# Reordered matmuls, a full-height bias product and a shorter chain of hand-overs in a fused embedding, attention and feed-forward kernel

**Trace summary.** How to read it: one execution, slowest core, us unless ns; L and a number is a source line. 1 busy time by engine, 2 the same in 40 slices (tenths; PEclk the granted TensorE clock), 3 DMA queues, 4 the chain that set the end, 5 groups by cost and what they waited for, 6 DMA issues and landing times.

```text
span 81.5 us, 1817 instructions; the slowest of 8 cores (79.4 to 81.5 us)
## 1 busy us (share of the span) xinstructions
PE 72.0 (88%) x736; PEld 46.9 (58%) x736; DVE 35.1 (43%) x119; ACT 30.1 (37%) x57; POOL 28.3 (35%) x39
## 2 busy tenths in 40 slices
PE   5799699968997999998999999939998999979870
PEld 5349256534367767474775747707664576966350
DVE  0300359897591479833720313502008866420160
ACT  0700231201623735055056544550435385329400
POOL 7000002100350032099999999960000002780000
PEclk9999999999999999999999999985899999999999
DMA  0999889999501000000000000000000000000003
GB/s 4 179 252 185 76 216 347 339 380 300 225 26 56 4 0 8 0 0 0 0 8 0 0 0 0 8 4 0 0 8 0 0 0 0 0 0 8 0 0 133
DMA packets 2810, 5.64 MB, mean 69 GB/s; under 512 B 457, under 2 KB 1233, under 8 KB 2674
## 3 DMA queue, kind: packets, MB, share of 16 engines
q1 hardware_dynamic: 2464, 5.32, 23.9%
q0 software_dynamic: 48, 0.13, 0.6%
q10 hardware_dynamic: 290, 0.07, 0.5%
HBM read 5.25 MB, written 0.27 MB: 68 GB/s over the span
## 4 chain that ended last, share of the span: by engine, by line
PE 40%; POOL 21%; DVE 16%; issue 12%; ACT 4%; DMA 2%; ACTq 0%; POOLq 0%; DVEq 0%
POOL ksum L378 14%; PE ps L850 5%; PE ps L1090 3%; PE ps L1139 3%; PE ps L792 3%; POOL rs L361 3%; PE ps L796 3%; PE ps L1135 3%; DMA brow<-in_kv_b 2%; PE ps L1058 2%; ACT kphi L465 2%; POOL hbx L384 2%; PE ps L941 2%; PE ps L811 2%; PE ps L974 2%
## 5 line engine op out<-in xcount | busy, mean ns | idle before, releaser
L465 ACT ACTIVATE kphi<-ps 128x1024 f32<-128x1024 f32 (+1 forms) x9 | 9.2, 1028 | 17.5 <-PE ps L946 17.5
L361 POOL TENSOR_TENSOR rs<-vw,mhalf 128x2 f32<-128x2 f32 (+1 forms) x5 | 3.4, 674 | 28.4 <-DVE vw L618 28.4
L850 PE MATMUL ps<-wkv,xT 128*128 128x512 f32 x24 | 11.7, 608 | 0.8 <-DVE wkv L571 0.8
L378 POOL TENSOR_TENSOR ksum<-ksum,kphi 128x1024 f32<-128x1024 f32 (+1 forms) x5 | 11.2, 2230 | 0.6
L642 DVE SCALAR_TENSOR_TENSOR kvt<-ps,sc,bkv 128x512 f32<-128x512 f32 x6 | 4.4, 748 | 6.5 <-PE ps L850 5.4
L411 POOL TENSOR_TENSOR rs<-ve,mhalf 128x1 f32<-128x1 f32 (+1 forms) x3 | 1.7, 560 | 15.0 <-DVE ve L766 15.0
L941 PE MATMUL ps<-orf,ks 32*128 32x128 f32 x128 | 6.3, 316 | 0.6 <-ACT kphi L465 0.6
L850 PEld LDWEIGHTS ps<-wkv,xT 128*128 128x128 f32 x24 | 4.2, 189 | 4.3 <-issue 3.1
L941 PEld LDWEIGHTS ps<-orf,ks 32*128 32x128 f32 x128 | 4.7, 201 | 3.2 <-issue 2.3
L946 PE MATMUL ps<-orfw,ksq 32*128 32x128 f32 x128 | 5.3, 283 | 0.0
L811 PE MATMUL ps<-xT,tokw 128*128 128x256 f32 x16 | 5.2, 454 | 0.0
(11 more groups left out here) (139 smaller groups left out, 124.8 us busy)
## 6 DMA issues: line engine op xcount, KB each, us to landing
restw<-in_rest_w SPq DMA_DIRECT2D x1, 1220.0 KB, 11.2
xT<-in_xcol SPq DMA_DIRECT2D x4, 256.0 KB, 7.9
xh<-in_xrow SPq DMA_DIRECT2D x4, 256.0 KB, 7.7
kvw<-in_kv_w SPq DMA_DIRECT2D x1, 512.0 KB, 6.6
qryw<-in_qry_w SPq DMA_DIRECT2D x1, 384.0 KB, 7.6
outw<-in_out_w SPq DMA_DIRECT2D x1, 384.0 KB, 8.8
out<-res SPq DMA_DIRECT2D x2, 128.0 KB
tokw<-in_tok_w SPq DMA_DIRECT2D x1, 129.5 KB, 2.8
```

The costliest lines, as they stand in the source:

```text
L361: nc.gpsimd.tensor_tensor(rs[:, cols], vw[:, 1, cols], mhalf[:, cols], ALU.pow).then_inc(rstd_ready, 1)
L378: nc.gpsimd.tensor_tensor(ksum[0:r], a, kphi[0:r, slot(g), :, :, 0:P], ALU.add).then_inc(ksum_ready, 2 if before == 1 else 1)
L465: nc.scalar.activation(by_pair, ps[0:r, S_BANK:S_BANK + PPH, 0:KD * P].rearrange("p j (k m) -> p j k m", k=KD), ACT.Exp).then_inc(phi_read ...
L850: ins = nc.tensor.matmul(ps[:, rotation_bank(e), 0:2 * D], halves(xT_chunk(CHUNK_OF[g]))[:, k, tile_cols(g)], w[:, k, :], start=k == 0, st ...
```

**Starting point.**

| what | value |
|---|---|
| time, median of 3 runs | 84.22 us (83.44 to 85.41) |
| the profiled execution's own time | 83.55 us |
| its span, slowest core (core 1) | 81.5 us |
| spans of the other cores | 79.4 to 80.1 us |
| mean granted TensorE clock, core 1 / each of the others | 0.979 / 1.000 |
| TensorE matmuls busy | 72.0 us (88%) |
| VectorE busy | 35.1 us (43%) |
| ScalarE busy | 30.1 us (37%) |
| GpSimd busy | 28.3 us (35%) |
| chain that ended last, by engine | PE 40%, POOL 21%, DVE 16%, issue 12%, ACT 4%, DMA 2% |

**Computes.**

```python
# x: (2, 1, 1024, 256) image tokens; x_txt: (2, 32) ids; D = 256, 16 heads of 16, 64 features, rank 64, FF 1024
h = tanh(x @ W1 + b1); energy = h @ W2 + b2
h = (x * softmax(energy, over the one layer)[..., None]).sum(1)
h = concatenate([h, w[x_txt]], axis=1)                       # 1056 rows
n = layernorm(h)
q, k, v = (split(n @ W.T + b) for W, b in ((Wq, bq), (Wk, bk), (Wv, bv)))
phi(z) = (exp(z @ orf.T / dk**0.25 - |z|^2 / (2 * sqrt(dk))) + 1e-6) / sqrt(64)
kv = phi(k)^T v; ksum = phi(k).sum(over rows)
h = h + ((phi(q) @ kv) / (phi(q) @ ksum)) @ Wo.T + bo
h = h + gelu(layernorm(h) @ U1 @ V1 + b1) @ U2 @ V2 + b2
```

**Patch.**

- **Front.** The filler matmuls ahead of the bias product go from 3 to 11, those after it from 5 to 4, and 2 new ones stand between the hidden layer and the energies of chunk 0. The bias row is held in a 128-partition tile that VectorE clears first, and its product has 128 rows, not 1; ScalarE copies the bias out before the tanh of chunk 0. Only tile 0 uses the weights as loaded; tile 1 uses centred ones. Tile 2 is projected into the bank of the sums, ahead of the turning of tile 0. VectorE centres both halves and takes the statistics of chunk 1 before it scales tile 0.
- **End of the key part.** Tile 8's sums, the mean of U1 and the scores of tile 7 now stand ahead of the first `key_sums`; the second query product stands before the key sums of tile 6.
- **Division.** VectorE's transpose reads each reciprocal spread over 16 columns, in place of a copy by ScalarE that wrote them spread.
- **Tail.** Tile 2's first half of the output projection comes before the second halves of the others; the statistics of tiles 0 and 1 are taken together; the image and the text columns of the low-rank product and of its scale are handled apart.

```diff
...
-RAW_TILES = [0, 1]
+RAW_TILES = [0]
 CHUNK_TILES = [[0, 1], [2, 3], [4, 5], [6, 7]]
...
-ROTATION = [("kv", 0), ("kv", 1), ("kv", 2), ("kv", 3), ("h", 2), ("h", 3), ("kv", 4), ("kv", 5), ("mean", 1), ("txt", 8),
+ROTATION = [("kv", 0), ("kv", 1), ("kv", 3), ("h", 2), ("h", 3), ("kv", 4), ("kv", 5), ("mean", 1), ("txt", 8),
             ("q", 0), ("q", 1), ("kv", 6), ("kv", 7)]
...
-PROJECTED = [e for e in ROTATION if e[0] in ("kv", "txt", "q")]
+PROJECTED = [("kv", 0), ("kv", 1), ("kv", 2), ("kv", 3), ("kv", 4), ("kv", 5), ("txt", 8), ("q", 0), ("q", 1), ("kv", 6), ("kv", 7)]
 READY_OF = {e: i + 1 for i, e in enumerate(PROJECTED)}
...
         tokw = sb("tokw", [P, width(TOK_COLS)])
-        brow = sb("brow", [1, 2 * D])
+        brow = sb("brow", [P, 2 * D])
         kvw = sb("kvw", [P, width(KV_COLS)])
...
         mean_part = sb("mean_part", [P, 2])
-        mean_row = sb("mean_row", [P, 2, 2 * D])
+        mean_row = sb("mean_row", [P, 2 * D])
         wq_sum = sb("wq_sum", [P, D])
...
         qphi = sb("qphi", [P, PAIRS, N2P])
-        den = sb("den", [P, KD, N2P])
         dent = sb("dent", [P, KD, N2P])
...
+        IMG_COLS, TXT_COLS = slice(0, OWN_IMG), slice(OWN_IMG, N2)
+        p_txt, root_txt = ps[:, R_BANK[0], 0:OWN_TXT], ps[:, R_BANK[1], 0:OWN_TXT]
...
         ids_in, idn_in, tok_in, row_in, kv_in, txtb_in, orf_in, out_in, qry_in, rest_in = (sem(n) for n in (
...
         bias_done, bias_ready, mean_done, centred = sem("bias_done"), sem("bias_ready"), sem("mean_done"), sem("centred")
-        orf_ready = sem("orf_ready")
+        orf_ready, row_cleared = sem("orf_ready"), sem("row_cleared")
         wkv_added, wq_added, u1_added = sem("wkv_added"), sem("wq_added"), sem("u1_added")
...
         den_done, num_done, att_ready = sem("den_done"), sem("num_done"), sem("att_ready")
-        rec_ready, spread_ready = sem("rec_ready"), sem("spread_ready")
         wo_done, y_copied, y_turned, y2T_ready = (sem(n) for n in ("wo_done", "y_copied", "y_turned", "y2T_ready"))
...
         def rotation_bank(e):
-            return USE_OF[e] % 2
+            return SUM_BANK if e == ("kv", 2) else USE_OF[e] % 2
...
             sum_k(8)
-            for t in range(TILES2):
-                r = ROWS2[t]
-                pool.wait_ge(var2_ready, t + 1)
-                nc.gpsimd.tensor_tensor(rs2[0:r, t:t + 1], ve2[0:r, t:t + 1], mhalf[0:r, 0:1], ALU.pow).then_inc(rstd2_ready, 1)
+            def rstd2(r, cols, done):
+                pool.wait_ge(var2_ready, done)
+                nc.gpsimd.tensor_tensor(rs2[0:r, cols], ve2[0:r, cols], mhalf[0:r, 0:cols.stop - cols.start], ALU.pow).then_inc(rstd2_ready, 1)
...
+            rstd2(P, slice(0, 2), 1)
+            rstd2(OWN_TXT, slice(2, 3), 2)
             for t in range(TILES2):
...
             act.dma_start(ids[:], ids_in_dram).then_inc(ids_in, 16)
-            act.dma_start(brow[:], kv_b).then_inc(row_in, 16)
+            act.wait_ge(row_cleared, 1)
+            act.dma_start(brow[0:1, :], kv_b).then_inc(row_in, 16)
             act.dma_start(idn[:], ident).then_inc(idn_in, 16)
...
+            spread_bias()
             act.wait_ge(tok_in, 16)
...
             exp_logits(0)
-            spread_bias()
             act.wait_ge(orf_in, 16)
...
-            def spread(hh):
...
-                act.wait_ge(rec_ready, hh + 1)
-                nc.scalar.activation(den[:, hh, :].rearrange("p (n d) -> p n d", d=DK),
-                                     rec[:, hh].rearrange("p n (i o) -> p (n i) o", o=1).to_broadcast([P, 2 * NB, DK]), ACT.Copy).then_inc(spread_ready, 1)
...
             place_sums(0, 1, kvs_den_ready)
             place_sums(1, 0, kvs_num_ready)
-            spread(0)
-            spread(1)
...
             nc.scalar.activation(warm[:, 1:2], warm[:, 0:1], ACT.Gelu_apprx_tanh)
...
+            def copy_p(cols, source, done):
+                act.wait_ge(p_done, done)
+                nc.scalar.activation(p_raw[:, cols], source, ACT.Copy).then_inc(p_copied, 1)
...
             copy_y(0)
             copy_y(1)
+            copy_y(2)
             place_y(0)
-            copy_y(2)
             place_y(1)
             place_y(2)
-            act.wait_ge(p_done, 1)
-            nc.scalar.activation(p_raw[:], ps[:, P_BANK, 0:N2], ACT.Copy).then_inc(p_copied, 1)
+            copy_p(IMG_COLS, ps[:, P_BANK, IMG_COLS], 1)
+            copy_p(TXT_COLS, p_txt, 2)
             act.wait_ge(rest_in, 16)
...
+            nc.vector.memset(brow[:], 0.0).then_inc(row_cleared, 1)
             f, c0, ok, le = (idf[:, i:i + 1] for i in range(4))
...
                 for g in RAW_TILES:
-                    ins = nc.vector.scalar_tensor_tensor(out=mean_row[:, g, :], in0=ps[:, MEAN_BANK, 0:2 * D], scalar=mean_part[:, g:g + 1], in1=bkv[:],
+                    ins = nc.vector.scalar_tensor_tensor(out=mean_row[:], in0=ps[:, MEAN_BANK, 0:2 * D], scalar=mean_part[:, g:g + 1], in1=bkv[:],
                                                          op0=ALU.mult, op1=ALU.add)
...
                     ins = nc.vector.scalar_tensor_tensor(out=kvt[:, g, :], in0=ps[:, bank, 0:2 * D], scalar=sc[:, g:g + 1],
-                                                         in1=mean_row[:, g, :] if g in RAW_TILES else bkv[:], op0=ALU.mult, op1=ALU.add)
+                                                         in1=mean_row[:] if g in RAW_TILES else bkv[:], op0=ALU.mult, op1=ALU.add)
                 elif kind == "q":
...
             centre(0)
+            centre(1)
+            image_statistics(1)
             scaled(0)
             mean_rows()
+            logits(1)
             project(("kv", 0))
-            project(("kv", 1))
-            centre(1)
-            image_statistics(1)
-            logits(1)
             weights(1)
             scales(1)
+            project(("kv", 1))
             scaled(1)
...
                 after(hh)
-                nc.vector.reciprocal(rec[:, hh], dent[:, hh, :].rearrange("p (n i d) -> p n i d", i=2, d=DK)[:, :, :, 0]).then_inc(rec_ready, 1)
+                step(hh, nc.vector.reciprocal(rec[:, hh], dent[:, hh, :].rearrange("p (n i d) -> p n i d", i=2, d=DK)[:, :, :, 0]))
...
             def turn_back(hh):
-                dve.wait_ge(spread_ready, hh + 1)
-                step(hh, nc.vector.transpose(rden[:, hh, :], den[:, hh, :]))
+                after(hh)
+                step(hh, nc.vector.transpose(rden[:, hh, :].rearrange("p (n d) -> p n d", d=DK),
+                                             rec[:, hh].rearrange("p n (i o) -> p (n i) o", o=1).to_broadcast([P, 2 * NB, DK])))
...
             invert(0)
+            turn_back(0)
+            attend(0)
             turn_den(1)
             invert(1)
-            turn_back(0)
-            attend(0)
             turn_back(1)
...
-            def statistics2(t):
-                dve.wait_ge(y_copied, t + 1)
-                then(nc.vector.bn_stats(st2[rows2(t), t, :], y2[rows2(t), t, :]))
-                then(nc.vector.bn_aggr(mv2[rows2(t), t, :], st2[rows2(t), t, :]))
-                nc.vector.tensor_scalar(ve2[rows2(t), t:t + 1], mv2[rows2(t), t, 1:2], NORM_EPS, None, ALU.add).then_inc(var2_ready, 1)
...
-            statistics2(0)
-            statistics2(1)
-            statistics2(2)
...
-            dve.wait_ge(p_copied, 1)
-            dve.wait_ge(root_done, 1)
-            nc.vector.tensor_tensor(pr[:], ps[:, ROOT_BANK, 0:N2], p_raw[:], ALU.mult).then_inc(pr_ready, 1)
+            def statistics2(tiles):
+                r, cols = rows2(tiles[0]), slice(tiles[0], tiles[-1] + 1)
+                for t in tiles:
+                    dve.wait_ge(y_copied, t + 1)
+                    ins = nc.vector.bn_stats(st2[r, t, :], y2[r, t, :])
+                then(ins)
+                for t in tiles:
+                    ins = nc.vector.bn_aggr(mv2[r, t, :], st2[r, t, :])
+                then(ins)
+                nc.vector.tensor_scalar(ve2[r, cols], mv2[r, cols, 1], NORM_EPS, None, ALU.add).then_inc(var2_ready, 1)
...
+            statistics2([0, 1])
+            statistics2([2])
...
+            def scale_p(cols, root, done):
+                dve.wait_ge(p_copied, done)
+                dve.wait_ge(root_done, done)
+                nc.vector.tensor_tensor(pr[:, cols], root, p_raw[:, cols], ALU.mult).then_inc(pr_ready, 1)
...
+            scale_p(IMG_COLS, ps[:, ROOT_BANK, IMG_COLS], 1)
+            scale_p(TXT_COLS, root_txt, 2)
...
                 pe.wait_ge(row_in, 16)
-                nc.tensor.matmul(ps[:, BIAS_BANK, 0:2 * D], ones[0:1, :], brow[0:1, :], start=True, stop=True).then_inc(bias_done, 1)
+                nc.tensor.matmul(ps[:, BIAS_BANK, 0:2 * D], ones[:], brow[:], start=True, stop=True).then_inc(bias_done, 1)
...
-                if USE_OF[e] < 2:
+                if e == ("kv", 2) or USE_OF[e] < 2:
                     return
...
                     else:
-                        pe.wait_ge(centred, KD)
+                        pe.wait_ge(centred, k + 1)
```

(37 more changed lines are left out.)

**Forecast.** TensorE was taken to bound nearly the whole span. Front 0.7, key part 1.4 and tail 0.4 sum to 2.5 us per core, up to 3.7 on the one setting the end; with half the clock's part, 84.2 becomes 81.3 us (79.8 to 83.3).

**Effect.** The kernel now needs 4.4% less time.

| what | before | after |
|---|---|---|
| time, median | 84.22 us (83.44 to 85.41) | 80.34 us (80.04 to 81.69) |
| ratio, 95% interval | | 0.956 (0.947 to 0.965) |
| profiled execution, its span | 83.55, 81.5 us | 80.40, 78.2 us |
| spans of the eight cores | 79.4 to 81.5 us | 76.3 to 78.2 us |
| lowest mean granted clock of a core | 0.979 | 0.997 |

The account below looks back on a forecast made before the run.

Parts of the forecast that it names:

- The way to 85.0 us: Strongest opposing case: front gains nothing, about 1 us of idle won, 1.8 us lost to new half-clock stretch; no own chance.
- Full speed before chunk 0, "about 0.9 us" off: Front: fillers without a gap should have TensorE at full speed before chunk 0's hidden layer, saving about 0.9 us.
- Centred weights for tile 1: "a new wait of about its size": Front: the 0.84 us wait for centred weights goes, but a new one of about its size comes, as tile 1 needs them.
- GpSimd follows the front: GpSimd's later sums, starting from the front's scales, should follow the front's net gain of 0.7 us.
- End of the key part, 1.4 us on every core: End of key part: tile 7's scores, U1 mean and tile 8's sums fill TensorE's wait for GpSimd's sum, saving 1.4 us.
- The clock, 1.2 us where it falls: After the key-part wait: if the granted clock stays full, about 1.2 us more returns on the core where it fell.
- Division nearly nothing: Division: a faster reciprocal buys almost nothing, since the output projection starts right behind other TensorE work.
- tail 0.4 us: Tail, ahead of the up projection: pieces and grouped statistics should take 0.4 us off a chain of hand-overs.

**Why the prediction was right in its direction and time, and mis-sized the front.**

The prediction was 81.3 us, and 80.34 us was measured. The main cause of the gain is the new start, with which TensorE reaches full speed early on every core. Put alone into the kernel before, the start (more fillers, a 128-row bias product) brought the time to 0.970 of it, 2.5 us. Taken out of the changed kernel it cost some 2 us (0.979 in place of 0.956). The forecast came within 1 us partly by luck: it gave the front too little and the key part too much, and its sum is off, since 84.2 less 2.5 and half of 1.2 is 81.1 us. In the mean of the eight cores the span fell by 2.8 us, where it had 2.5 us for every core. The way to 85.0 us, with a front that gains nothing and a clock that falls somewhere else, did not come.

- **Full speed before chunk 0, "about 0.9 us" off: right for a single core, mis-sized for the kernel.** The hidden layer went from 1.91 to 1.03 us as said. With the start alone changed, the scores of tile 0 began 1.0 us earlier in the mean of the eight cores (21.41 us, before 22.39). What the step left out is that the time is that of the slowest of eight cores, and that the old start can make the cores differ. In the traces of two kernels with it, TensorE was at full speed at tile 0's projection on six cores (1.96 us) and at half speed on two (3.59 to 3.76 us), which ended 1.0 to 2.6 us after the others. The traced execution of the kernel before had no such core; its slowest, of 81.5 us, was the one whose clock fell. In one of its timed executions, of 83.73 us, three cores ended at 81.0 to 81.6 us and five at 79.4 to 80.1, all at clock 1.000; that TensorE rose late on the three is inferred, not traced. In the changed kernel the start is worth some 2 us, not 0.9. In the kernel before it gave 2.5 us, of which a part may be falls of the clock that did not come; this was not parted.
- **Why the start works.** With the first 22 matmuls over one row in place of 128, all else equal, the bias product behind them took 2.08 us on all eight cores (changed kernel: 1.02 us on seven), and the kernel 82.47 us. So the rows of a matmul count for the rise, and not only that TensorE is busy. With the gap ahead of the bias product back and 128 rows kept it took 81.06 us, so the gap is worth 0.7 us. With only the product put back to one row, one execution took 82.69 us and three 84.64 to 85.11. That points to the product as a large part of the start, but the one trace, of the 82.69 us, has every core at full speed in time, so how the product costs this stays open. The Trainium skill, "TensorE: Matmul & The Clock Gate", section "What's actually happening", says that a clock gate with levels of 1.2 and 2.4 GHz follows how busy TensorE has been recently. The two speeds agree with the trace (1.91 and 1.03 us for the same matmuls). That being busy is enough does not: with sixteen one-row matmuls added ahead of a one-row product, one core was busy for all of 6.00 us with a granted clock of 0.50.
- **Centred weights for tile 1: "a new wait of about its size" was right in effect.** On core 0 two waits for VectorE, of 0.20 and 0.31 us, stand where one of 0.84 us was. Undoing this part alone left the time at 80.44 us; it is worth 0.2 us in the front of an undisturbed core.
- **GpSimd follows the front: right.** On core 0 the scores of tile 6, far behind the front, start 2.50 us earlier, and in the mean of the eight cores 1.3 us (50.32 us, before 51.66). On two of eight cores the loads took part of that: they wait 1.0 and 1.6 us for chunk 1's rows.
- **End of the key part, 1.4 us on every core: mis-sized.** With this order changed alone, core 4 gained 0.93 us from the scores of tile 0 to the transposes, with the wait gone. A wait of 0.36 us for ScalarE ahead of tile 6's scores took its place, since tile 8's sums no longer stand there.
- **The clock, 1.2 us where it falls: right mechanism, somewhat more.** In the changed kernel with the old order of the key part put back, the stretch from the scores of tile 6 to the transposes took 9.80 us on a core with clock 0.979 and 8.31 us on one with 1.000, so 1.5 us.
- **Division nearly nothing, tail 0.4 us: right in the main**, 0.17 and 0.29 us on core 0.

The parts do not add up: 2.5 us for the start, 1.3 for the key part, about 0.5 for division and tail and none for the tiles are 4.3 us, against a measured 3.7 us (0.044 of 84.22). A late rise and a fall of the clock both act through the slowest core, so the first two terms can count the same time twice; loads can take some back as well. How the 0.6 us divide was not isolated.

**What to carry to other kernels.**

Compare equal matmuls across the cores, not only the granted clock: a core that has not yet risen to full speed showed there as 1.00, and the slowest of eight sets the time. Where TensorE would stand ahead of the first real work, give it matmuls over all 128 rows. Try a one-row broadcast product there as a 128-row one over a cleared tile, and look at every execution, not at one trace: fillers ahead of a one-row product gave 82.69 us once and over 84.6 us three times, no better than the old start (82.72). A wait that follows a fixed chain on a slow engine is filled best with work that is ready anyway; ask what took that work's old place.

**What the runs showed of the hardware that was not expected.**

- Twenty-two matmuls over one row without a gap left TensorE at 1.2 GHz, where the same number over 128 rows brought it to 2.4 GHz before 5 us on core 0 (5.06 and 4.15 us in all).
- After sixteen one-row fillers and a one-row product a core stayed at 1.2 GHz until about 20 us, through over 8 us of 128-row ones; the page's granted clock for it was 1.000.
- With the same start (fillers of 3 and 5 around a one-row product) the rise came before 9 us on one core and after 14 us on two others of the same execution.
- After a wait of 1.37 us on all eight cores the granted clock fell on two of them only (0.979), at 1.5 us each.
